# Graph attention on one core: two items' rows gathered raw during the table stage

## The edit

The first two items are gathered from `x` itself and not from the table, as soon as their indices are there, so GpSimd waits for the table's stores only before item 2. Their index loads are issued by SyncE within the table's batches (8 and 11). After the table's 33 batches come ten more, five for each of the two items (3, 3, 3, 3 and 2 tiles): they take their rows from `gx`, pass them through the same steps, and VectorE writes the result back into `gx` in place of `pf`; nothing is stored. The first scores wait for all 43 batches.

```diff
--- before.py
+++ after.py
@@ -39,6 +39,9 @@
 NB = 3
 UP = 3
 BATCHES = 33
+RAW = 2
+RAW_PARTS = [(c0, min(NB, CH - c0)) for c0 in range(0, CH, NB)]
+ALL_BATCHES = BATCHES + RAW * len(RAW_PARTS)
 NP = BATCHES * NB * P
 WT = 216
 HID = 4 * D
@@ -106,7 +109,7 @@
         more_i = sb("more_i", [P, 1], I32)
 
         px = sb("px", [P, UP, NB, D])
-        rstd = sb("rstd", [P, BATCHES * NB])
+        rstd = sb("rstd", [P, ALL_BATCHES * NB])
         pst = sb("pst", [P, UP, NB, 6])
         pmv = sb("pmv", [P, UP, NB, 2])
         plv = sb("plv", [P, UP, NB])
@@ -285,19 +288,34 @@
 
             return r * (per * UN // slots) + ((j - back) // slots + 1) * per
 
-        def batches(body, eng, depth, at_end=None):
-
-
-            for b in range(2 * UP):
+        def batches(body, eng, depth, total=ALL_BATCHES, rounds=2):
+
+
+            for b in range(rounds * UP):
                 body(b, b // UP, b % UP, 0, min(depth, b + 1))
-            with eng.Fori(2, BATCHES // UP) as t:
+            with eng.Fori(rounds, BATCHES // UP) as t:
                 b0 = eng.snap(t * UP)
                 for s in range(UP):
                     body(b0 + s, t, s, 0, depth)
-            if at_end:
-                at_end()
-            for s in range(depth - 1):
-                body(BATCHES + s, BATCHES // UP + s // UP, s % UP, s + 1, depth)
+            for b in range(BATCHES, total + depth - 1):
+                body(b, b // UP, b % UP, max(0, b - total + 1), depth)
+
+        def raw_part(b):
+
+            if not isinstance(b, int) or b < BATCHES:
+                return None
+            i, k = divmod(b - BATCHES, len(RAW_PARTS))
+            return (i,) + RAW_PARTS[k]
+
+        def rows_of(b):
+            part = raw_part(b)
+            return part[2] if part else NB
+
+        def wait_raw(eng, i, c0, m):
+
+            for q, (g0, n) in enumerate(GROUPS):
+                if c0 < g0 + n and g0 < c0 + m:
+                    eng.wait_ge(gathered[i][q], 16 * n)
 
         def group(w, q):
 
@@ -336,6 +354,12 @@
             def load_rows(t, s):
 
                 sp.dma_start(px[:, s], xb[bass.ds(t, 1), s].rearrange("a p j d -> (a p) j d")).then_inc(px_loaded[s], 16)
+
+            def load_edges(w, j):
+
+                g = sp.value_load(item_i[0:1, 0, bass.ds(w, 1)], min_val=0, max_val=G - 1)
+                sp.dma_start(edg[:, j], edges[:, bass.ds(g, 1)].rearrange("p a k c -> p (a k) c")).then_inc(idx_loaded[j], 16)
+                sp.dma_start(drow[0:CH * H, j, :], dst_row[bass.ds(g, 1)].rearrange("a c e -> (a c) e")).then_inc(idx_loaded[j], 16)
 
             def xl_step(b, t, s, lo, hi):
 
@@ -353,20 +377,14 @@
                     load_rows(t, s)
                     if isinstance(b, int) and b == UP:
                         load_weights()
-
-            def load_edges(w, j):
-
-                g = sp.value_load(item_i[0:1, 0, bass.ds(w, 1)], min_val=0, max_val=G - 1)
-                sp.dma_start(edg[:, j], edges[:, bass.ds(g, 1)].rearrange("p a k c -> p (a k) c")).then_inc(idx_loaded[j], 16)
-                sp.dma_start(drow[0:CH * H, j, :], dst_row[bass.ds(g, 1)].rearrange("a c e -> (a c) e")).then_inc(idx_loaded[j], 16)
-
-            def first_edges():
-
-                sp.wait_ge(tables, 1)
-                load_edges(0, 0)
-
-            batches(xl_step, sp, 6, first_edges)
-            for w in range(1, UN):
+                    if isinstance(b, int) and b >= 2 * UP + 2 and b % UP == 2:
+                        w = b // UP - 2
+                        if w == 0:
+                            sp.wait_ge(tables, 1)
+                        load_edges(w, w)
+
+            batches(xl_step, sp, 6, BATCHES, 2 + RAW)
+            for w in range(RAW, UN):
                 load_edges(w, w)
 
             def step(w, j, r, lo, hi):
@@ -442,18 +460,19 @@
             nc.gpsimd.memset(accs[:, :, AW + H:AW + H + 1], 1.0).then_inc(consts, 1)
 
 
-            for s in range(UP):
-                pool.wait_ge(xl_stored[s], 16 * (BATCHES // UP))
-
             def gathers(w, j, r):
                 pool.wait_ge(idx_loaded[j], in_slot(r, j, 0, UN, 32))
                 if not (isinstance(w, int) and w < UN):
                     pool.wait_ge(v_msg, done(w, UN))
+                rows = x if isinstance(w, int) and w < RAW else xl_tab
+                if isinstance(w, int) and w == RAW:
+                    for s in range(UP):
+                        pool.wait_ge(xl_stored[s], 16 * (BATCHES // UP))
                 alone(pool, pool_passed)
                 for q, (c0, m) in enumerate(GROUPS):
                     for c in range(c0, c0 + m):
                         pool.indirect_dma_start(
-                            out=gx[:, j, c, :], out_offset=None, in_=xl_tab,
+                            out=gx[:, j, c, :], out_offset=None, in_=rows,
                             in_offset=bass.IndirectOffsetOnAxis(ap=edg[:, j, 0, c:c + 1], axis=0),
                         ).then_inc(gathered[j][q], 16)
 
@@ -488,14 +507,22 @@
                     pe.wait_ge(p_ht, b - 1)
                     if not (isinstance(b, int) and b < UP + 2):
                         pe.wait_ge(p_add, b - (UP + 1))
-                    for n in range(NB):
+                    m = rows_of(b - 2)
+                    for n in range(m):
                         ins = pe.matmul(p_out[k][:, n], pht[:, k, n * P:(n + 1) * P], w_lr[:, 0:D],
-                                        start=n == 0, stop=n == NB - 1)
+                                        start=n == 0, stop=n == m - 1)
                     ins.then_inc(p_mm, 1)
                 if lo <= 0 < hi:
-                    pe.wait_ge(px_loaded[s], t * 16 + 16)
-                    for n in range(NB):
-                        ins = pe.transpose(p_bank[s][:, n * P:(n + 1) * P], px[:, s, n], ident[:])
+                    part = raw_part(b)
+                    if part:
+                        i, c0, m = part
+                        wait_raw(pe, i, c0, m)
+                        for n in range(m):
+                            ins = pe.transpose(p_bank[s][:, n * P:(n + 1) * P], gx[:, i, c0 + n], ident[:])
+                    else:
+                        pe.wait_ge(px_loaded[s], t * 16 + 16)
+                        for n in range(NB):
+                            ins = pe.transpose(p_bank[s][:, n * P:(n + 1) * P], px[:, s, n], ident[:])
                     ins.then_inc(p_tr, 1)
                     if isinstance(b, int) and b in (0, 2, 3):
                         table_sums((0, 2, 3).index(b) + 1)
@@ -508,7 +535,7 @@
 
                 c0, n = GROUPS[q]
                 if isinstance(w, int) and w == 1 and q < 2:
-                    pe.wait_ge(p_add, BATCHES)
+                    pe.wait_ge(p_add, ALL_BATCHES)
                 else:
                     pe.wait_ge(v_leak, group(w, q - 2))
                 pe.wait_ge(gathered[(j - 1) % UN][q], in_slot(r, j, 1, UN, 16 * n))
@@ -642,14 +669,16 @@
                 if lo <= 2 < hi:
                     k = (s - 2) % UP
                     act.wait_ge(p_stats, NB * (b - 1))
-                    nc.scalar.activation(plv[:, k], pmv[:, k, :, 1], ACT.Ln, bias=eps_t[:]).then_inc(p_ln, 1)
+                    m = rows_of(b - 2)
+                    nc.scalar.activation(plv[:, k, 0:m], pmv[:, k, 0:m, 1], ACT.Ln, bias=eps_t[:]).then_inc(p_ln, 1)
                     act.wait_ge(p_ln, b - 1)
-                    nc.scalar.activation(rstd[:, bass.ds((b - 2) * NB, NB)], plv[:, k], ACT.Exp, scale=-0.5).then_inc(p_rstd, 1)
+                    nc.scalar.activation(rstd[:, bass.ds((b - 2) * NB, m)], plv[:, k, 0:m], ACT.Exp, scale=-0.5).then_inc(p_rstd, 1)
                 if lo <= 0 < hi:
                     act.wait_ge(p_tr, b + 1)
                     if not (isinstance(b, int) and b < UP):
                         act.wait_ge(p_mm, b - (UP - 1))
-                    nc.scalar.activation(pht[:, s], p_bank[s][:, 0:NB * P], ACT.Copy).then_inc(p_ht, 1)
+                    m = rows_of(b)
+                    nc.scalar.activation(pht[:, s, 0:m * P], p_bank[s][:, 0:m * P], ACT.Copy).then_inc(p_ht, 1)
 
             batches(xl_step, act, 3)
             act.wait_ge(consts, 11)
@@ -816,12 +845,13 @@
             def xl_step(b, t, s, lo, hi):
 
                 if lo <= 3 < hi:
-                    if not (isinstance(b, int) and b < 2 * UP):
+                    part = raw_part(b - 3)
+                    if not part and not (isinstance(b, int) and b < 2 * UP):
                         dve.wait_ge(xl_stored[s], (t - 1) * 16)
                     dve.wait_ge(p_rstd, b - 2)
                     dve.wait_ge(p_mm, b - 2)
-                    for n in range(NB):
-                        ins = V.scalar_tensor_tensor(pf[:, s, n], p_out[s][:, n], rstd[:, bass.ds((b - 3) * NB + n, 1)],
+                    for n in range(rows_of(b - 3)):
+                        ins = V.scalar_tensor_tensor(gx[:, part[0], part[1] + n] if part else pf[:, s, n], p_out[s][:, n], rstd[:, bass.ds((b - 3) * NB + n, 1)],
```

(18 more changed lines are left out.)

## The program it belongs to

```python
# x: (12500, 128), src and dst: (200000,), dst sorted, edge_attr_128: (200000, 128), f32; 8 heads of 16
h  = layer_norm(x, ln1_w)                      # per row
xl = h @ lin_l_w.T + lin_l_b                   # "the table": one row per node
xr = h @ lin_r_w.T + lin_r_b
e  = edge_attr @ lin_edge_w.T
z  = leaky_relu(xl[src] + xr[dst] + e, 0.2)
logits = einsum('ehc,hc->eh', z, att)
alpha  = softmax of logits over the edges of one dst
x1 = x + segment_sum(xl[src] * alpha, dst) + attn_bias
x2 = x1 + relu(layer_norm(x1, ln2_w) @ fc_w.T) @ proj_w.T
out = layernorm(x + x2)
```

## Where the time went without the edit

| | |
|---|---|
| time, median of 3 | 2087.2 us (2086.47 to 2087.33) |
| profiled execution: its time, its span | 2092.07 us, 2090.3 us |
| busy in the span | PE 91%, DVE 91%, ACT 74%, POOL 72% |
| gathers (POOL, line 455) | 1568, mean 951 ns, 541.9 us idle before them |
| chain that ended last | POOL 70%, issue 24%, DVE 2%, DMA 1%, PE 1% |

### One profiled run, no edit

One profiled execution on the slowest core, in us unless ns is written; L12 is line 12 of the kernel. 1 busy time (PEld: TensorE's weight loads), 2 busy tenths in 40 slices (PEclk: granted clock), 3 DMA queues, 4 the chain that ended last, 5 costly groups with the idle time before them and its releaser, 6 DMA issues.

```text
span 2090.3 us, 64985 instructions
## 1 busy us (share of the span) xinstructions
PE 1905.4 (91%) x20469; PEld 1821.7 (87%) x20469; DVE 1900.7 (91%) x5701; ACT 1540.0 (74%) x3797; POOL 1498.7 (72%) x1583
## 2 busy tenths in 40 slices
PE   7589999999999999999999999999999999999996
PEld 5588888889999898889898888888898898989895
DVE  8589999999999999999999999999999999999994
ACT  4367777777777777777777777777777777777773
POOL 1477777777777777777777777777777777777770
PEclk9899999999999999999999999999999999999997
DMA  6534344333444444444444444444444433333331
GB/s 198 168 112 118 114 120 120 121 120 121 121 121 121 121 121 120 121 121 120 121 121 121 120 121 121 121 120 121 120 121 120 120 121 120 121 121 121 120 97 13
DMA packets 156133, 250.93 MB, mean 120 GB/s; under 512 B 51776, under 2 KB 116416, under 8 KB 156096
## 3 DMA queue, kind: packets, MB, share of 16 engines
q1 hardware_dynamic: 105920, 147.62, 23.0%
q0 software_dynamic: 50176, 102.86, 17.2%
HBM read 236.51 MB, written 13.83 MB: 120 GB/s over the span
## 4 chain that ended last, share of the span: by engine, by line
POOL 70%; issue 24%; DVE 2%; DMA 1%; PE 1%; POOLq 0%; ACT 0%; SPq 0%; DVEq 0%; ACTq 0%
POOL gx L455 70%; DMA px<-x_in 1%; PE pag L539 1%; DVE pf L824 0%; DVE pst L839 0%; DMA gx<-xl_tab,edg 0%; DMA xl_tab<-pf 0%; DVE msg L1036 0%; PE pag L613 0%; DVE pmv L835 0%; POOLq L311 0%; POOLq L451 0%; PE pz L492 0%; POOLq L271 0%; PE pz L516 0%
## 5 line engine op out<-in xcount | busy, mean ns | idle before, releaser
L455 POOL DMA_INDIRECT gx<-xl_tab,edg x1568 | 1491.0, 951 | 541.9 <-issue 541.9
L516 PE MATMUL pz<-w_e,ea 128*128 128x128 f32 x3136 | 560.9, 284 | 42.5 <-DMA gx<-xl_tab,edg 39.7
L516 PEld LDWEIGHTS pz<-w_e,ea 128*128 128x128 f32 x3136 | 444.3, 193 | 63.3 <-issue 62.1
L665 ACT ACTIVATE zr<-pz 128x512 f32<-128x512 f32 x448 | 242.1, 540 | 215.4 <-DVE pz L859 119.0
L718 ACT ACTIVATE m<-m 128x1792 f32<-128x1792 bf16 x112 | 399.1, 3563 | 0.0
L539 PE MATMUL pag<-msg,m 128*128 128x136 f32 x3136 | 387.7, 282 | 2.2 <-DVE msg L1036 2.2
L539 PEld LDWEIGHTS pag<-msg,m 128*128 128x128 f32 x3136 | 375.9, 192 | 2.4 <-DVE msg L1036 2.4
L518 PE MATMUL pz<-gx,ident 128*128 128x128 f32 x1792 | 348.0, 276 | 0.0
L525 PE MATMUL pz<-xrw,mt 128*128 128x128 bf16 x4704 | 338.0, 220 | 0.0
L865 DVE SCALAR_TENSOR_TENSOR zl<-pz,zr 128x512 f32<-128x512 f32 x448 | 274.9, 614 | 57.7 <-ACT zr L665 57.5
L525 PEld LDWEIGHTS pz<-xrw,mt 128*128 128x128 bf16 x4704 | 303.4, 99 | 5.5
(11 more groups left out here) (150 smaller groups left out, 2963.5 us busy)
## 6 DMA issues: line engine op xcount, KB each, us to landing
ea<-ea_t_in SPq DMA_DIRECT2D x112, 896.0 KB
gx<-xl_tab,edg POOLq DMA_INDIRECT x1568
xq<-x_in SPq DMA_DIRECT2D x112, 64.0 KB
xw<-x_in SPq DMA_DIRECT2D x112, 64.0 KB
out_rows<-ob SPq DMA_DIRECT2D x112, 64.0 KB
px<-x_in SPq DMA_DIRECT2D x33, 192.0 KB, 2.4
xl_tab<-pf SPq DMA_DIRECT2D x33, 192.0 KB, 2.2
drow<-dst_row_in SPq DMA_DIRECT2D x112, 56.0 KB
```

Source lines behind the costliest of these rows:

```text
L455: pool.indirect_dma_start(out=gx[:, j, c, :], out_offset=None, in_=xl_tab, in_offset=bass.IndirectOffsetOnAxis(ap=edg[:, j, 0, c:c + 1], a ...
L516: pe.matmul(pz[:, q % 2, k], ea[:, (j - 1) % 2, (c0 + k) * P:(c0 + k + 1) * P], w_e[:], start=k == 0, stop=False)
L665: nc.scalar.activation(zr[:, c0:c0 + n], pz[:, q % 2, 0:n], ACT.Relu).then_inc(a_relu, 1)
```

## Forecast, written ahead of the run

It took GpSimd's gather stream to bound the kernel after the table: a stream ending 16 us earlier, less 3 us for a slower table and 1 us for waits, gives 12 us less, 2075 us, range 2067 to 2085.

## On the chip

The kernel needs nearly the same time, 0.16% more.

| | before | after |
|---|---|---|
| time, median of 20 runs | 2086.41 us (2083.02 to 2090.25) | 2089.98 us (2087.05 to 2091.89) |
| profiled execution: its time, its span | 2092.07 us, 2090.3 us | 2088.89 us, 2087.1 us |
| first gather of item 2 / item 4 starts | 108.36 / 145.30 us | 81.91 / 134.85 us |
| last gather starts | 2040.40 us | 2037.19 us |

The ratio after to before is 1.0016 with a 95% interval of 1.0009 to 1.0022: 3.6 us slower, not 12 us faster. One caution for all that is read from this pair of traces: the profiled execution of before (2092.07 us) is longer than any of the 20 timed runs of before, and that of after (2088.89) lies a little under its median. The traces therefore show the change 3.2 us shorter where the medians show it 3.6 us longer. They show where the time goes; what the change is worth is told by the medians.

What follows compares the result with a forecast made beforehand.

Steps and rivals of the forecast that it cites:

- the 28 gathers hide behind the table: Table stage: 28 gathers, 35 us, leave GpSimd's bounding stream and are hidden behind the table.
- 3 us for a slower table: Table stage: DMA share already 0.74 at 234 GB/s, gathers add some 50 GB/s; 3 us allowed for a slower table.
- strongest way to the other side: Gathers stretch 20 table batches, about 12 us; compute engines can't run under 17.5 us per item: about 2095 us; slower 0.07.
- the raw batches move the end of the batches by 16 us: Behind the table: ten raw batches, 1.67 us each, end at about 84 us, not 68; first score matmuls about 89.
- item 4's gathers wait for item 0's buffer and start at about 126 us: At item 4: buffer free only after item 0's message product; gathers start at about 126 us instead of 142.7.
- The stream ends 16 us earlier: GpSimd's gather stream to its end: item 4's earlier start makes it end 16 us earlier, not 35.
- VectorE and TensorE catch up: After the late start: some 20 us behind the stream, they catch up 0.25 us per item, in about 80 items.

## Afterwards

### Why the prediction was wrong

It said 2075 us (2067 to 2085), 12 us less; the kernel takes 2089.98 us against 2086.41. **The main cause: the 35 us taken out of the gather stream came to a lead of only 10.4 us at item 4, and within 20 items that lead was eaten down to 1.7 us by gathers that VectorE holds up, above all with its match operation** (`m`, 1.08 us per item, which writes the one-hot of destinations and reads both operands from SBUF; 8.7 us of held gathers in items 8 to 23, beside 2.9 us from short operations of two SBUF operands).

Two pairs of kernels show the second half, each pair with and without the change, with the operation halved to 64 columns at the same length. With its second operand in PSUM no gather is held and the change makes the kernel 3.5 us faster (2077.63 against 2081.14 us); with the operand in SBUF the change made it 1.9 us slower (2091.28 against 2089.37). So the held gathers took 5.4 us off what the change is worth. The rest of the way from 3.5 us to the 12 us forecast is lost before item 4, most of it (6.4 us) in the table stage, which became 9.4 us longer and not 3: with nothing gathered there the kernel took 2085.09 us, against 2089.79 for the kernel before beside it.

The count, from the two traces of before and after, at 1.2505 us per gather: 28 gathers out of the stream -35.0; the stream goes on at 81.91 instead of 72.47 us, +9.4; the wait for item 0's buffer +17.2; gathers longer than usual and other slips 13.6 instead of 8.4 us, +5.2; sum -3.2, as the last gathers' starts say (2037.19 and 2040.40).

- **That the 28 gathers hide behind the table: right.** They ran from 25.9 to 60.8 us beside the table's batches.
- **"3 us for a slower table": this term of the sum was too small by 6.4 us.** The table's end moved by 9.4 us. The DMA engines moved 232 GB/s in 20 to 60 us against 234 before, so the gathers' bytes came in place of the table's; VectorE waited 8.2 us for rows of x, where the kernel before has no such wait. With the hidden gathers taken out and the rest kept, the stream went on at 75.5 us and not 81.9, so the gathers cost 6.4 us; the other 3.0 us stay with what else the change put there, and no run divides them. The prediction had the DMA share of 0.74 and the added 50 GB/s before it and still took their sum for nearly free. Its strongest way to the other side had 12 us here, which was nearer.
- **That the raw batches move the end of the batches by 16 us: about right.** It moved by 13 us (77.4 to 90.5). On top of a table 9.4 us late the first score matmul came at 96.7 us, not at 89. Without the ten batches item 4's gathers started 8.2 us earlier and the kernel took 2084.58 us, against 2089.79 for the kernel before beside it.
- **That item 4's gathers wait for item 0's buffer and start at about 126 us: right mechanism, but late by the table's excess.** With the 3 us for the table they were due at 129 us; they waited 17.5 us and started at 134.85. The 6.4 us by which the table was later than estimated pass on to them: without the hidden gathers they start at 128.2 us (without the raw batches at 126.6). The row taken for item 4's first gather in the kernel before (142.70 us) was the last but one of item 3; item 4 began at 145.30, so the forecast start was worth 19 us and not 16, and the lead that came of it was 10.4 us. That slip brought the forecast nearer to the result by luck.
- **"The stream ends 16 us earlier", the lead at item 4 carried on to the end: this is the step that failed.** It takes for granted that the stream keeps its pace, with gathers that nothing on VectorE can lengthen. That pace of 17.5 us per item was read in the steady window, where the compute engines wait for the gathers and so stand at nearly the same, harmless point when a gather starts. Once they are behind and run free, one item takes them 17.12 us (359.98 to 377.10 us, two starts of the match operation), and that was also 13 gathers plus 0.87 us of stretching, 0.67 of it in the gather that starts within the match operation: the stream fell into step with the operation that holds it, and paid 18.2 us per item from item 8 to 24. By item 24 the lead was 1.7 us. The two kernels in which the change was left out in part lost as much on the same stretch: from 17.1 to 6.5 us of lead without the hidden gathers, from 18.7 to 8.7 us without the raw batches.
- **That VectorE and TensorE catch up: right, and faster than said.** 17.12 us against 17.5 us per item is 0.4 us, not 0.25, and the stretched gathers shortened the way for them: in the changed kernel they were in step again at item 24, not after some 80. With no gather held they ran at 17.15 us per item until about item 52.
- **The strongest way to the other side** was put as compute engines that can't run under 17.5 us per item. They can. It was the gathers that could not hold their pace next to free-running compute engines.

What stays open: in the traces the change is 3.2 us shorter, in the medians of 20 runs 3.6 us longer. So the count above explains why the lead melts, and not the last 6.8 us between these two differences. The trace of before holds 8.4 us of slips and comes from an execution 5.7 us above the median of its kernel; how many slips a median run of before has was not measured. With no gather held the traces keep only 1.5 of the 3.5 us to the last gather; the rest lies in the tail behind it. Nor was it shown why item 4's wait was 3 us longer with the PSUM operand; its trace has TensorE at a granted clock of 0.90 in 120 to 140 us, where the changed kernel has 1.00.

### What to carry to other kernels

Work that is taken out of the front of a bounding stream pays only up to the next thing the stream waits for: here item 0's buffer, which item 4 needs and which comes free behind the very batches that the change added. Before moving traffic into a stage, see whether that stage's loads already set its pace; here 28 gathers beside it made it 6.4 us longer, at an unchanged total of 232 GB/s. And a pace read where one engine follows another can be an effect of that order: ask what the follower does to the leader when it runs free, by looking at the few stretches where it does (here seven of the 1568 gathers of before took over 1.3 us, six of them in the first eight items).

### What the runs showed of the hardware

- A gather of GpSimd (an indirect DMA issue, its indices in SBUF) that starts within VectorE's match operation with its two SBUF inputs ends about 0.8 us after that operation does. Started 0.3 us into it, it takes 1.60 to 1.62 us instead of 0.94; 0.6 us into it, 1.29 to 1.30 us; 0.1 us into it, 1.80 to 1.82 us (in the kernel before). It does so at 1792 values in 1.08 us and at 896 values in 1.09 us alike. With one of the inputs in PSUM it takes 0.94 or 0.95 us in the same places (193 gathers). Behind the start of a VectorE operation of some 0.27 us with two SBUF inputs it takes 1.02 to 1.08 us. This is what the Trainium skill, "SBUF — State Buffer", section "Who interferes with whom", says of such a pair: a VectorE instruction with two SBUF inputs contends with a GpSimd instruction that reads SBUF, and one with at most one SBUF input, outside VectorE's 2-port modes, doesn't. The four runs with the altered match operation agree with both halves.
- The price is not a share but a matter of phase: with the altered operation, of 1.08 us per item, the SBUF operand cost 8.2 us of 2089 in the kernel before and 13.7 us in the changed one, though the operation overlaps a gather in all but at most one of the 112 items in both. Most gathers start ahead of it or so late in it that little is left to wait for.
- TensorE's clock falls in the gap behind the table. Before, it was granted 0.72 on the mean of 60 to 95 us, and 0.50, the lower of its two levels (1.2 GHz), in 70 to 85 us; TensorE had been idle from 66.1 to 76.9 us. With the change it was granted 1.00 in 80 to 85 us, when TensorE was busy 4.03 of 5 us, and 0.50 from 90 to 100 us; it fell at about 90 us, 1.4 us into a stretch of 3.4 us in which TensorE stood idle between the last batch and item 0 (88.5 to 91.9 us). The first score matmuls, at 96.7 us, ran at the lower level.
